# Attention heads: loads issued behind the last stores, and the next weights' scaling behind GpSimd's last split

**Profiler page.** One profiled execution on the slowest core, in us unless ns is written; L12 is line 12 of the kernel. 1 busy time (PEld: TensorE's weight loads), 2 busy tenths in 40 slices (PEclk: granted clock), 3 DMA queues, 4 the chain that ended last, 5 costly groups with the idle time before them and its releaser, 6 DMA issues. The chain is left out here.

```text
span 2973.9 us, 94419 instructions
## 1 busy us (share of the span) xinstructions
PE 2635.1 (89%) x36424; PEld 1624.7 (55%) x36424; DVE 2263.6 (76%) x4398; ACT 1646.1 (55%) x2421; POOL 214.1 (7%) x228
## 2 busy tenths in 40 slices
PE   6889999899989998999999978999997999218996
PEld 3332566666656665656557623555554666216774
DVE  3459898789979987999889933655555999685877
ACT  2320777677767776777677765111114777215663
POOL 1237000000000000000000020000000000000000
PEclk8985999999999999999999989999998999659998
DMA  4243011101110111011110001000000333413442
GB/s 141 95 96 72 3 27 28 25 7 28 27 28 4 27 27 28 10 21 27 28 28 5 6 4 53 29 14 28 14 0 8 96 99 103 124 29 100 119 122 64
DMA packets 158662, 133.50 MB, mean 45 GB/s; under 512 B 103097, under 2 KB 135996, under 8 KB 153276
## 3 DMA queue, kind: packets, MB, share of 16 engines
q1 hardware_dynamic: 152571, 124.08, 17.6%
q10 hardware_dynamic: 4224, 4.19, 0.4%
q0 software_dynamic: 1536, 0.40, 0.1%
HBM read 79.98 MB, written 46.66 MB: 43 GB/s over the span
## 5 line engine op out<-in xcount | busy, mean ns | idle before, releaser
L712 DVE TENSOR_REDUCE attn_pm<-attn_MS 128x1 f32<-128x512 f32 (+3 forms) x2304 | 1334.6, 640 | 171.0 <-PE attn_MS L756 144.2
L698 ACT ACTIVATE attn_PT<-attn_ES 128x1024 f32<-128x1024 f32 (+5 forms) x1152 | 1040.0, 951 | 370.8 <-PE attn_ES L791 366.5
L806 PE MATMUL attn_OP<-attn_PT,attn_VH 128*17 128x512 f32 (+3 forms) x4608 | 648.8, 562 | 0.2
L756 PE MATMUL attn_MS<-head_KX,head_QX 96*32 96x512 bf16 (+11 forms) x3456 | 399.4, 393 | 6.6 <-DVE attn_pm L712 3.5
L756 PE MATMUL attn_MS<-after_attention,attn_QX 96*32 96x512 bf16 (+10 forms) x2880 | 324.0, 358 | 2.8 <-issue 1.7
L791 PE MATMUL attn_ES<-head_QX,head_KX 99*32 99x512 bf16 (+8 forms) x3456 | 288.9, 368 | 41.7 <-issue 21.1
L756 PE MATMUL attn_MS<-attn_KX,attn_QX 96*32 96x512 bf16 (+7 forms) x2880 | 320.3, 371 | 1.3 <-DVE attn_pm L712 1.1
L791 PE MATMUL attn_ES<-attn_QX,after_attention 99*32 99x512 bf16 (+10 forms) x2880 | 244.0, 359 | 4.8 <-ACT attn_PT L698 4.4
L791 PE MATMUL attn_ES<-attn_QX,attn_KX 99*32 99x512 bf16 (+10 forms) x2880 | 242.2, 357 | 6.0 <-ACT attn_PT L698 4.4
L756 PEld LDWEIGHTS attn_MS<-head_KX,head_QX 96*32 96x32 bf16 x3456 | 158.8, 97 | 122.0 <-DVE attn_pm L712 59.1
L1195 PE MATMUL l0out_ring<-l0out_w,l0out_sT 128*128 128x512 f32 x512 | 225.0, 592 | 0.0
(11 more groups left out here) (295 smaller groups left out, 3363.8 us busy)
## 6 DMA issues: line engine op xcount, KB each, us to landing
vk_beta<-front_vk SPq DMA_DIRECT2D x8, 1024.0 KB, 4.1
kq_transposed<-l0out_w_in SPq DMA_DIRECT2D x8, 1024.0 KB, 5.0
delta_VK<-vk_beta SPq DMA_DIRECT2D x32, 256.0 KB, 2.8
delta_QK<-kq_transposed SPq DMA_DIRECT2D x32, 256.0 KB, 2.9
attn_QX<-qk_parts SPq DMA_DIRECT2D x60, 128.0 KB, 7.2
after_attention<-attn_out SPq DMA_DIRECT2D x18, 256.0 KB
x_res<-in_L_attn_x_dram ACTq DMA_DIRECT2D x8, 512.0 KB, 8.0
qk_parts<-project_hi SPq DMA_DIRECT2D x8, 512.0 KB, 2.9
```

The lines of the kernel that those rows point to most:

```text
L698: nc.scalar.activation(PT[u % NPT][:, 512 - wa:512 + wb], ES[half][:, 512 - wa:512 + wb], ACT.Exp, scale=DH ** -0.5).then_inc(exp_done, 1)
L712: nc.vector.tensor_reduce(pm[r][:, i, c:c + 1], MS[slot][:, 0:w], AX.X, ALU.max).then_inc(max_taken, 1)
L756: last = nc.tensor.matmul(MS[slot][r, 0:seen], QX[b][0:ROWS, i * P + 32 * g:i * P + 32 * g + 32], KX[b][0:ROWS, 512 * c:512 * c + seen], s ...
L806: last = nc.tensor.matmul(OP[32 * j:32 * j + DH + 1, 512 - w:512], VH[b][:, kt, :], PT[(2 * n + half) % NPT][:, o:o + w], start=(kt == 0), ...
```

**Starting point.**

| what | us |
|---|---|
| median of 3 runs (2969.75 to 2982.99) | 2980.59 |
| the profiled execution's own span | 2973.9 |
| PE busy; DVE; ACT; POOL | 2635.1; 2263.6; 1646.1; 214.1 |
| PE waiting between 400 and 1690 us for the rows of the maxima (`attn_QX<-attn_parts`) | 1.3, once |
| PE waiting between 1690 and 1830 us for `head_QX<-attn_parts` | 13.8, once |
| SyncE: issue of a head's first load, three heads in a row | 1353.24, 1450.01, 1543.04 |
| SyncE: last load and first of the last stores behind the third | 1548.27, 1550.52 |
| landing of one such load after its issue, median | 6.5 to 7.2 |
| DVE idle before it divides the first group (L883), waiting for a DMA | 64.7 |
| granted TensorE clock, share of full speed: 1700 to 1730; 1740 to 1750; 1750 to 1760; 1760 to 1770 | 1.00; 0.50; 0.87; 1.00 |

**Reference program.**

```python
Q = (x @ Wq + bq).reshape(B, S, Hn, Dh)      # S = 4096, Hn = 16, Dh = 16; K and V alike
logits = jnp.einsum('bqhd,bkhd->bhqk', Q, K) * scale
logits = jnp.where(causal, logits, -jnp.inf)
attn = jax.nn.softmax(logits, axis=-1)
gated = attn * gate[:, None, None, :]
out = jnp.einsum('bhqk,bkhd->bqhd', gated, V).reshape(B, S, E)
return out @ Wo + bo
...
x = x + ga * attention(h)                    # ga scales Wo and bo, gb the next stage's weights
x = x + gb * ffn(layernorm(x) * (1 + cb) + sb)
```

**Patch.** SyncE's twelve loads for head h + 3 are issued behind the stores of head h's last rows rather than ahead of them; both still wait for the same semaphores. VectorE waits, ahead of `after_max`, until GpSimd's fourth and last operation on the last head's maxima is done.

```diff
@@ SyncE, turn(h, b, more)
-                if more:
-
-                    sp.wait_ge(exp_scores, HALVES * h + HALVES)
-                    sp.sem_inc(sheld, 1)
-                    load(h + NB, b)
                 sp.wait_ge(o_evac, 5 * h + 6)
                 sp.sem_inc(sheld, 1)
                 for j in range(TILES):
                     store(h, 1, j, j, last_out)
+                if more:
+                    sp.wait_ge(exp_scores, HALVES * h + HALVES)
+                    sp.sem_inc(sheld, 1)
+                    load(h + NB, b)
@@ VectorE
             take_turned(H - 1, entry_count(H, 0), 0)
+            dve.wait_ge(split, 4 * H + 4)
             if after_max:
                 after_max(dve)
```

More of the change, by code:

```diff
@@ L605, in turn @@
                         first_loads(sp)
+                sp.wait_ge(o_evac, 5 * h + 6)
+                sp.sem_inc(sheld, 1)
+                for j in range(TILES):
+                    store(h, 1, j, j, last_out)
                 if more:
@@ L610, in turn @@
                     load(h + NB, b)
-                sp.wait_ge(o_evac, 5 * h + 6)
-                sp.sem_inc(sheld, 1)
-                for j in range(TILES):
-                    store(h, 1, j, j, last_out)
             for j in range(TILES):
```

**After the run.** Faster: a run takes 0.7% less time than it did.

The changed kernel takes 2958.39 us (median of 4 runs, 2954.96 to 2961.49) where the kernel before, measured beside it, takes 2978.89 us (4 runs, 2969.75 to 2982.99). The ratio is 0.993, with a 95% interval of 0.9911 to 0.9949: 20.5 us off.

A forecast was written before the change was run, and what follows sets the result against it. Around the last head one chain was taken to bound the kernel: VectorE's copy of maxima, GpSimd's split, three small DMAs, first scores. 13.8 + 2 + 1 = 17 us off, 2980.6 to about 2964 us, range 2955 to 2979 us.

The forecast's parts named there:

- The whole 13.8 us goes.: At the last head: TensorE's 13.81 us standstill, with GpSimd's split held off by VectorE's scaling, would vanish entirely.
- The doubt that the row issues, now inside the scaling, would be held off in their turn: Last head: GpSimd's three row issues come out near 1743 us, time stays near 2980 us; chance one in six.
- The clock, 2 us back.: Last head's start: standstill halved TensorE's clock, four steps taking 11.5 us against 8.0; 2 us of the 3.5 counted saved.
- The loads, 1 us.: Loads moved some 7 us cost nothing and may remove the 1.3 us wait for rows; 1 us counted saved.

**Why the prediction was nearly right, and which term was not.**

The main cause of the result is that VectorE no longer holds GpSimd off ahead of the last head. Before, the first operation of the last split took 14.73 us in place of 0.53, and TensorE waited 13.8 us for the rows that come of it; after, it takes 0.52 us and the wait is gone. With VectorE's wait alone the kernel took 2963.86 us beside 2980.99 us, 17.1 us off, where the whole change gave 20.5 us. The rest comes from the moved loads: alone they gave 2976.47 us, 4.5 us off. The two add up to 21.6 us, the whole change within the noise of the runs.

- *"The whole 13.8 us goes."* Right: from the last split to the end of attention the two traces differ by 14.3 us, and the six kernels of the experiments repeat it (94.7 us where the split is held, 79.6 to 80.6 us where it is not). The reading that VectorE's scaling held GpSimd off was put to the test by giving VectorE reductions of the same length over the same tiles, with one SBUF input: VectorE was busy 14.4 us on end, and the split took 0.53 us. Nor is it the amount that VectorE writes: a later GpSimd addition beside a VectorE operation with one SBUF input and a full 128x512 output took 1.28 us, and 1.26 us without such a neighbour. So it is operations with two SBUF inputs that do it. The Trainium skill says so on its page "SBUF — State Buffer", section "Who interferes with whom": a VectorE instruction with two SBUF inputs contends with a GpSimd instruction that reads SBUF, one with a single input outside the two-port modes does not. Both halves agree with the traces here, 14.73 us against 0.53 us.
- *The doubt that the row issues, now inside the scaling, would be held off in their turn* (one in six). They were not: three issues took 1.56 us in the midst of it, as for the head ahead of it, where VectorE had no such work. By the same section the issue of a DMA from GpSimd needs the write side, which an operation with two inputs leaves free (the page marks this as inferred); the 1.56 us agree.
- *The clock, 2 us back.* Right in direction, too large. It was argued that the standstill had halved the clock and that this would be saved. Of the last head's start, four steps took 11.5 us before and 10.7 us after, so 0.8 us came back: the clock falls for a short stretch at this place without the standstill too (0.86 granted from 1723 to 1735 us after, 0.64 from 1744 to 1756 us before). The next stage's first 16 products took 3.69 us at a granted clock of 1.00 before and 6.73 us at 0.62 after, which hides 3.0 us of the gain between the two traces. No part of the change did this: they took 5.41 us with the wait alone and 5.41 us with the loads moved alone.
- *The loads, 1 us.* This is the term that failed in size. It counted only the 1.3 us for which TensorE had once waited for rows of the maxima, and held that moving loads wanted most of a head later costs and brings nothing. The two traces differ by 6.8 us from the first split to the last, and the loads moved alone gave 4.5 us (0.6 to 8.0). The wait for rows that the term was made of fell by only 0.8 us, from 1.3 to 0.5 us; the rest came from idle times of TensorE at the jump of its loop, which the forecast did not have. Loads that nobody waits for still cost, as long as they come in a burst: cut to a sixteenth of their bytes, they gave 21.9 us from the first split to the last, and spread over half a head with all their bytes they gave 22.2 us, 1410.3 us in place of 1432.5. The change gathered between a fifth and a third of that, since it only moved the burst off the jump in TensorE's program, where the idle time fell from some 6.7 to some 3.4 us. Put off into mid-head, the burst cost 8 to 12 us more than where the change has it (1437.6 us against 1430.0 and 1425.7 in two executions).

The forecast of 17 us had 13.8 + 2 for the last head and 1 for the loads; measured alone, the two gave 17.1 us (interval 11.0 to 20.9) and 4.5 us. So the 3.5 us that it fell short of the measured 20.5 us are about what the loads' term lacked, though the runs' noise is as large as that. The interval is too wide to price the clock's term.

How a burst of loads stops TensorE was narrowed, not closed. The profile names no releaser for the idle times, and they follow TensorE's jump. By the list of DMA queues, taken microsecond by microsecond, the last packet of 16 KB of the instruction queue ahead of TensorE's going on at 593.02 us (before) moves from 588 us, beside 31 packets of the loads, and takes 11.8% of the 16 engines' time in that microsecond; after, where TensorE goes on at 588.84 us, it moves from 586 us, alone, and takes 6.1%. TensorE goes on 4 to 5 us behind that packet's start before and 2 to 3 us after. The rows do not say for which engine a packet is. So delayed fetches of instructions fit the place. The Trainium skill, on "Runtime: NRT & Kernel Launch", section "Instruction fetch mechanics", says that instructions come in blocks of 16 KiB through a DMA queue of their own, and that a taken branch breaks the fetching ahead when its target is not in the two blocks at hand; the size of the packets and the 3.3 to 3.8 us left at each jump with no burst running agree. No run delayed a fetch by itself, so this stays the best reading. That the burst costs the time is shown; the way by which it acts is argued.

**What to carry to other kernels.**

When an engine's short operation takes many times its usual duration once, look at what the others begin beside it: here GpSimd's small operation was caught behind VectorE's bulk work with two SBUF inputs, which had 48 us to spare (VectorE still idles 47.6 us behind it once it comes later). One wait that puts the chain's own link first was worth 14 us in the traces and 17 us in the times. And transfers that nobody waits for are not free when they are issued in a burst: here it paid to spread the prefetches for later turns over half a turn (2942.13 us in place of 2958.39), and with the same bytes that was worth as much as leaving nearly all of them out.

**What the runs showed of the hardware that had not been expected.**

- GpSimd's operation was not let in between VectorE's operations. It began while the first of six was running, back to back, and waited out all six: 14.73 us in place of 0.53.
- A program that streams 36,000 matmuls loses some 22 us in 15 heads to twelve loads of 128 KB a head issued in a burst, though the DMA engines' mean busy share from 300 to 1700 us is 0.13. Spread, the same loads cost nothing that can be measured (1410.3 us against 1410.6 with a sixteenth of the bytes).
- The jump at the end of a loop over three heads stops TensorE for 3.3 to 3.8 us with no burst of loads running (15 jumps in five traces), and for 5.2 to 7.8 us in the middle of one (nine jumps in three traces).
- Behind such a jump TensorE runs for a few microseconds at half the full clock, 1.2 in place of 2.4 GHz: before, 0.50 to 0.53 was granted from 593 to 599 us, and 1.00 from there. Over the 27 us behind the stop, a stretch with almost no idle time, the mean was 0.89:

```profile
593.00:620.00 27.00, 26.98 (x420) 13.02 (x424) 21.11 (x37) 18.04 (x19) 0.00 (x0) 0.89 0.12 18
```

With the spread loads, behind a shorter stop:

```profile
590.00:617.00 27.00, 27.00 (x436) 13.83 (x440) 22.33 (x38) 19.30 (x20) 0.00 (x0) 0.94 0.15 46
```

The length of the stop does not decide this: behind the third jump before, a stop of 6.84 us, the mean was 0.94, and behind the second with the spread loads, 3.74 us, it was 0.89. From 620 to 645 us before, where no stop lies just ahead, it is 1.00. A stop costs more than its own length, then, whether long or short.
- From first to last split, the spread loads took 15.8 us of idle time from TensorE (56.2 to 40.4 us) and 6.5 us of busy time for the same 25267 matmuls (1376.3 to 1369.9 us). The granted clock's mean went from 0.98 to 0.99, which fits the second part; that it was the clock is not shown.
